# Slot lists for the experts' gathers and scatters, and a combine split over ScalarE and GpSimd

## What was changed

The route block makes, by comparisons on VectorE and matmuls of marks in bf16, two lists with one entry per slot: which row to fetch, and where to send the result. It writes the normed rows to DRAM in token order, and clears the array of results. The expert block gathers its rows by the first list and scatters its results by the second, so that results lie in token order. The qkv block and the combine block read them with plain loads. In the qkv block ScalarE scales the rows and GpSimd adds them to x; x and the rows have three buffers, the parts of q and k two. The loops of the qkv block over its eight steps are written out, but for that of TensorE, and one more release of semaphores with a barrier stands ahead of attention.

```diff
...
+        marks = r.sb("marks", [P, MARKS])
+        highs, lows, nth, line = (marks[:, lo:hi] for lo, hi in zip(MARK_AT, MARK_AT[1:]))
...
+            rows = done_dram.rearrange("(c p q) d -> c p q d", p=P, q=4)
+            per = rows.shape[0] // NBLK
+            for i in range(NBLK):
+                for c in range(i * per, (i + 1) * per):
+                    sp.dma_start(rows[c], g["zeros"][:].unsqueeze(1).to_broadcast([P, 4, D])).then_inc(cleared, 16)
+                sp.wait_ge(normed, i + 1)
+                sp.dma_start(tiles(rows_dram, i), x[:, i * TPB:(i + 1) * TPB, :]).then_inc(rows_out, 16)
+            sp.wait_ge(cleared, 16 * rows.shape[0])
+            sp.wait_ge(rows_out, 16 * NBLK)
...
-            pool.wait_ge(cleared, 16 * (NE * CAP // (4 * P)))
-
-            for j in range(TOPK):
-                pool.wait_ge(placed, j + 1)
-                for i in range(NT):
-                    nc.gpsimd.indirect_dma_start(
-                        out=slots_dram, out_offset=bass.IndirectOffsetOnAxis(ap=put[:, j, i:i + 1], axis=0),
-                        in_=x[:, i, :], in_offset=None, bounds_check=NE * CAP - 1, oob_is_err=False)\
-                        .then_inc(scattered, 16)
-            pool.wait_ge(scattered, 16 * TOPK * NT)
...
+                done(nc.vector.tensor_scalar(put[:], put[:], P - 1, None, ALU.bitwise_and))
+                done(nc.vector.tensor_copy(low[:, j], put[:]))
+                done(nc.vector.tensor_tensor(high[:, j], loc[:], low[:, j], ALU.subtract))
+
+            def mark(j, h):
+
+                own = slice(h * NP, (h + 1) * NP)
+                nc.vector.tensor_tensor(is_high[j][:, own], high[:, j, own].unsqueeze(2).to_broadcast([P, NP, SLOTT]),
+                                        highs.unsqueeze(1).to_broadcast([P, NP, SLOTT]), ALU.is_equal)\
+                    .then_inc(high_marked, 1)
+                nc.vector.tensor_tensor(is_low[j][:, own], low[:, j, own].unsqueeze(2).to_broadcast([P, NP, P]),
+                                        lows.unsqueeze(1).to_broadcast([P, NP, P]), ALU.is_equal).then_inc(low_marked, 1)
+                dve.wait_ge(high_marked, PIECES * j + h + 1)
+                nc.vector.tensor_tensor(of_slot[j][:, own, 1], is_high[j][:, own],
+                                        nth[:, j * NT + h * NP:j * NT + (h + 1) * NP].unsqueeze(2)
+                                        .to_broadcast([P, NP, SLOTT]), ALU.mult).then_inc(nth_ready, 1)
+
+            def list_slots():
+
+                dve.wait_ge(listed, 1)
+                line_ps, nth_ps = slot_ps[:, 0], slot_ps[:, 1]
+                done(nc.vector.tensor_copy(nths[:], nth_ps))
+                done(nc.vector.scalar_tensor_tensor(out=row[:], in0=nths[:], scalar=float(P), in1=line_ps,
+                                                    op0=ALU.mult, op1=ALU.add))
+                done(nc.vector.tensor_scalar(empty[:], nth_ps, 0.0, float(4 * NE * CAP), ALU.is_equal, ALU.mult))
+                done(nc.vector.tensor_scalar(second[:], nth_ps, float(NT + 1), float(TOK), ALU.is_ge, ALU.mult))
+                done(nc.vector.scalar_tensor_tensor(out=dest[:], in0=row[:], scalar=-float(P), in1=empty[:],
+                                                    op0=ALU.add, op1=ALU.add))
+                done(nc.vector.scalar_tensor_tensor(out=row[:], in0=row[:], scalar=-float(P), in1=second[:],
+                                                    op0=ALU.add, op1=ALU.subtract))
+                done(nc.vector.tensor_scalar(row[:], row[:], 0.0, None, ALU.max))
+                done(nc.vector.tensor_copy(g["fetch"][:], row[:]))
+                done(nc.vector.tensor_copy(g["send"][:], dest[:]))
...
             place_all(0)
+            for h in range(PIECES):
+                mark(0, h)
             choose(1)
             done(nc.vector.tensor_tensor(m[:], best[:, 0, :], best[:, 1, :], ALU.add))
             done(nc.vector.reciprocal(m[:], m[:]))
-            dve.wait_ge(placed, 1)
             place_all(1)
+            for h in range(PIECES):
+                mark(1, h)
+            list_slots()
...
+            for j in range(TOPK):
+                for h in range(PIECES):
+                    own = slice(h * NP, (h + 1) * NP)
+                    act.wait_ge(high_marked, PIECES * j + h + 1)
+                    nc.scalar.activation(of_slot[j][:, own, 0], is_high[j][:, own], ACT.Copy, scale=line)\
+                        .then_inc(line_ready, 1)
...
+                for h in range(PIECES):
+                    pe.wait_ge(low_marked, PIECES * j + h + 1)
+                    pe.wait_ge(nth_ready, PIECES * j + h + 1)
+                    pe.wait_ge(line_ready, PIECES * j + h + 1)
+                    for i in range(h * NP, (h + 1) * NP):
+                        ins = nc.tensor.matmul(slot_ps[:].rearrange("p a c -> p (a c)"), is_low[j][:, i, :],
+                                               of_slot[j][:, i].rearrange("p a c -> p (a c)"),
+                                               start=(j == 0 and i == 0), stop=(j == TOPK - 1 and i == NT - 1))
+            ins.then_inc(listed, 1)
...
+            def fetch(i):
+
+                on(pool, "xT_ps_ready", KD * (i - NX + 1))
+                for j in range(TPB):
+                    c = i * TPB + j
+                    nc.gpsimd.indirect_dma_start(
+                        out=x[i % NX][:, j, :], out_offset=None, in_=rows_dram,
+                        in_offset=bass.IndirectOffsetOnAxis(ap=g["fetch"][:, c:c + 1], axis=0),
+                        bounds_check=TOK - 1, oob_is_err=True).then_inc(x_in[i % NX], 16)
+
+            def send(i):
+
+                for j in range(TPB):
+                    c = i * TPB + j
+                    pool.wait_ge(s["y_ready"], c + 1)
+                    nc.gpsimd.indirect_dma_start(
+                        out=done_dram, out_offset=bass.IndirectOffsetOnAxis(ap=g["send"][:, c:c + 1], axis=0),
+                        in_=y[i % 2][:, j, :], in_offset=None, bounds_check=TOPK * TOK - 1, oob_is_err=False)\
+                        .then_inc(stored[i % 2], 16)
+
+            fetch(0)
             split(0, "w2", w2, w2s, "y_ps_ready", TPB * HPE)
-            for e in range(1, NE):
-                split(e, "w1", w1, w1s, "h_ps_ready", EM * HPE)
-                split(e, "w2", w2, w2s, "y_ps_ready", TPB * HPE)
+            fetch(1)
+            fetch(2)
+            for i in range(STEPS):
+                e = i // HPE + 1
+                if e < NE:
+                    if i % HPE == 0:
+                        split(e, "w1", w1, w1s, "h_ps_ready", EM * HPE)
+                    else:
+                        split(e, "w2", w2, w2s, "y_ps_ready", TPB * HPE)
+                if i + NX < STEPS:
+                    fetch(i + NX)
+                send(i)
...
+                if i >= NB:
+                    sp.wait_ge(stored[i % NB], 16 * (i // NB))
+                sp.dma_start(x[i % NB][:], tiles(x_in, i)).then_inc(x_loaded[i % NB], 16)
+                for j in range(TOPK):
+                    sp.dma_start(got[i % NB][:, j], tiles(done_dram, j * NBLK + i)).then_inc(fetched[i % NB], 16)
...
+            def load(i):
+                if i >= NB:
+                    sp.wait_ge(x_stored[i % NB], 16 * (i // NB))
+                    sp.wait_ge(s["ln"], LN_OPS * (i - NB + 1))
+                sp.dma_start(x[i % NB][:], tiles(x_in, i)).then_inc(x_loaded[i % NB], 16)
+                for j in range(TOPK):
+                    sp.dma_start(got[i % NB][:, j], tiles(done_dram, j * NBLK + i)).then_inc(fetched[i % NB], 16)
...
+            def combine(i):
+                pool.wait_ge(x_loaded[i % NB], 16 * (i // NB + 1))
+                for j in range(TOPK):
+                    pool.wait_ge(scaled, TOPK * i + j + 1)
+                    if j:
+                        pool.wait_ge(combined, 16 * i + 8)
+                    nc.gpsimd.tensor_tensor(x[i % NB][:], x[i % NB][:], got[i % NB][:, j], ALU.add).then_inc(combined, 8)
+
+            combine(0)
             for i in range(NBLK):
                 ln_gpsimd(nc, pool, i, mv, s)
-                if i + 2 < NBLK:
-                    fetch(i + 2)
+                if i < LAST:
+                    combine(i + 1)
...
+            for i in range(LAST):
+                ln_vector(nc, dve, i + 1, x[(i + 1) % NB], xn, stat, mv, norm_sems)
                 lows(i)
-                take_v(i, b)
+                take_v(i, i // BPB)
                 ln_low(nc, dve, i + 1, xT, xT_ps, s)
...
+            def scale(i):
+                act.wait_ge(fetched[i % NB], 16 * TOPK * (i // NB + 1))
+                for j in range(TOPK):
+                    for c in range(TPB):
+                        n = j * NT + i * TPB + c
+                        y = got[i % NB][:, j, c, :]
+                        t = nc.scalar.activation(y, y, ACT.Copy, scale=g["share"][:, n:n + 1])
+                    t.then_inc(scaled, 1)
...
+            for i in range(LAST):
+                scale(i + 1)
```

(185 more changed lines are left out.)

40 lines of the change are left out of this document (9 added, 31 removed).

## The computation

```python
logits = xf @ gate_w.T
scores = softmax(logits)
topv, topi = top_k(scores, 2)
gates = topv / sum(topv)
# loc: place of a token in its expert's list, first choices first; cap = 1024
valid = loc < cap
flat_idx = where(valid, topi * cap + loc, 0)
disp = zeros(8 * cap, 256).at[flat_idx].add(xf * valid)
h = relu(einsum('ecd,ehd->ech', disp, fc1_w) + fc1_b)
eo = einsum('ech,ehd->ecd', h, fc2_w) + fc2_b
out = sum(eo.reshape(8 * cap, 256)[flat_idx] * gates * valid, over the two choices)
x = x + 0.5 * out
```

## Baseline

| what | value |
|---|---|
| median of three executions | 3531.55 us |
| profiled execution, its own time / span of its profile | 3534.07 / 3532.3 us |
| TensorE, VectorE, ScalarE, GpSimd busy | 75, 55, 49, 39% |
| one indirect DMA's issue on GpSimd, with the gap to the next | 1.28 to 1.32 us |
| first transfer issued by the second expert block | 3038.46 us |
| DMA rate while the second route block loads and clears (2880 to 2920 us) | 317 GB/s |
| GpSimd addition of 128x1024 values (in the state-space block) | 2391 ns |

### Its profile

How to read it: one execution, slowest core, us unless ns; L and a number is a source line. 1 busy time by engine, 2 the same in 40 slices (tenths; PEclk the granted TensorE clock), 3 DMA queues, 4 the chain that set the end, 5 groups by cost and what they waited for, 6 DMA issues and landing times. The chain is left out here.

```text
span 3532.3 us, 54470 instructions
## 1 busy us (share of the span) xinstructions
PE 2661.1 (75%) x20433; PEld 2178.8 (62%) x20496; DVE 1926.6 (55%) x3112; ACT 1719.7 (49%) x3174; POOL 1378.0 (39%) x744
## 2 busy tenths in 40 slices
PE   0598957888888887982499984558888872499980
PEld 0497825666666666972388874446666662488880
DVE  8753318888888895543233325546666652233323
ACT  1343428888989984420244431235555530244430
POOL 7110019888988881114522325200000004522327
PEclk9798979999999998985699996789999975799995
DMA  6111642223333121132233225665555542232225
GB/s 230 50 47 54 207 93 65 55 75 85 86 74 83 39 50 66 43 133 88 95 99 94 75 86 176 204 141 108 109 115 109 105 150 87 94 99 82 79 80 178
DMA packets 288926, 352.13 MB, mean 100 GB/s; under 512 B 29733, under 2 KB 230222, under 8 KB 286004
## 3 DMA queue, kind: packets, MB, share of 16 engines
q1 hardware_dynamic: 272708, 313.62, 32.9%
q0 software_dynamic: 12288, 31.60, 2.8%
q10 hardware_dynamic: 3696, 3.67, 0.3%
HBM read 234.11 MB, written 116.40 MB: 99 GB/s over the span
## 5 line engine op out<-in xcount | busy, mean ns | idle before, releaser
L909 POOL TENSOR_TENSOR mam_dBu<-mam_Bq,mam_dtu 128x1024 f32<-128x1024 f32 x256 | 604.3, 2391 | 39.7 <-DVE mam_h L1070 21.7
L1070 DVE TENSOR_TENSOR_SCAN mam_h<-mam_dA_ps,mam_h_last,mam_dBu 128x512 f32<-128x512 f32 x384 | 466.1, 1264 | 63.4 <-ACT mam_dA_ps L969 44.4
L1167 PE MATMUL mam_hT_ps<-g_ident,mam_h 128*128 128x128 f32 x2048 | 331.8, 298 | 74.9 <-ACT mam_hT L982 72.2
L969 ACT ACTIVATE mam_dA_ps<-mam_dt,g_neg_A 128x512 f32<-128x512 f32 x512 | 364.7, 712 | 21.2 <-DVE mam_h L1070 19.6
L1167 PEld LDWEIGHTS mam_hT_ps<-g_ident,mam_h 128*128 128x128 f32 x2048 | 273.4, 196 | 164.7 <-ACT mam_hT L982 118.9
L1610 ACT ACTIVATE expert_hid_high<-expert_h_ps,expert_b 128x512 fp32r<-128x512 f32 x256 | 176.5, 689 | 366.9 <-PE expert_h_ps L95 344.3
L982 ACT COPY mam_hT<-mam_hT_ps 128x512 f32<-128x512 f32 x512 | 307.6, 602 | 63.0 <-PE mam_hT_ps L1167 62.7
L99 DVE TENSOR_TENSOR expert_hid_low<-expert_h_ps,expert_hid_high 128x512 fp32r<-128x512 f32 x256 | 177.1, 692 | 233.9 <-ACT expert_h_ps L1610 233.9
L2205 ACT ACTIVATE att_probs<-att_S_ps,att_shift 128x256 f32<-128x256 f32 x512 | 201.0, 475 | 190.2 <-DVE att_shift L2113 188.4
L93 PE MATMUL expert_y_ps<-expert_w_high,expert_hid_high 128*128 128x256 f32 x1024 | 287.1, 280 | 0.0
L94 PE MATMUL expert_y_ps<-expert_w_high,expert_hid_low 128*128 128x256 f32 x1024 | 284.6, 278 | 0.0
(11 more groups left out here) (295 smaller groups left out, 6698.0 us busy)
## 6 DMA issues: line engine op xcount, KB each, us to landing
mam_Bq<-bc_T SPq DMA_DIRECT2D x32, 1024.0 KB, 12.7
att_Kw<-k_parts SPq DMA_DIRECT2D x128, 256.0 KB, 4.8
proj_T<-inp_o SPq DMA_DIRECT2D x16, 1024.0 KB, 6.9
slots<-g_zeros SPq DMA_DIRECT2D x32, 512.0 KB, 7.8
expert_w<-in_fc_T_dram SPq DMA_DIRECT2D x16, 1024.0 KB, 6.7
expert_x<-slots SPq DMA_DIRECT2D x32, 512.0 KB, 4.9
expert_w<-in_fc_dram SPq DMA_DIRECT2D x16, 1024.0 KB, 9.2
done<-expert_y SPq DMA_DIRECT2D x32, 512.0 KB, 3.2
```

The source lines that it names most:

```text
L909: nc.gpsimd.tensor_tensor(dBu[b // 2 % NB][:], Bq[q][:, m:m + 2, :], dtu[:, k:k + 1, :].to_broadcast([P, 2, BLK]), ALU.mult)\
L969: nc.scalar.activation(dA_ps[b % NA][:], dt[c % 2][:, k, :], ACT.Exp, scale=g["neg_A"][:, k, st:st + 1]).then_inc(s["dA_ready"], 1)
L1070: nc.vector.tensor_tensor_scan(h[U % NH][:, m, :], dA_ps[b % NA][:], dBu[b // 2 % NB][:, m % 2, :], first, ALU.mult, ALU.add).then_inc(s[" ...
L1167: t = nc.tensor.transpose(hT_ps[e % NP][:, j * P:(j + 1) * P], flat[:, tile * QS + j::NTB], g["ident"][:])
```

## Expected

TensorE was taken to bound the kernel only in the expert stages among the four places changed. Savings of 94 (route) + 35 (combine) + 30 (qkv) = 159 us, less 2 us for a barrier, gave 3374 us, range 3335 to 3415.

## Measured

Change in run time: -5.5%.

The changed kernel takes 3333.33 us (median of four, 3332.84 to 3335.83) against 3529.24 us for the kernel before in the same runs (four, 3524.32 to 3533.88): a ratio of 0.9447, 95% interval 0.943 to 0.9463, or 196 us less. The forecast was 3374 us, with a range that ended at 3335: the gain was foreseen at 157 us and is a quarter larger.

The account below looks back on a forecast made before the run.

Parts of the forecast that it names:

- The route blocks: Two route blocks: the end comes from VectorE instead of 64 GpSimd scatters; about 47 us saved each time, 94 us in all.
- the first gathers: Start of the stage after each route block: the first block's four gathers cost about 2 us more than one load.
- the marking of the slots: Route blocks, on VectorE: comparisons and a product over 2048 + 4096 + 2048 elements, an estimated 10.9 us per choice.
- The 3 us put down for the matmuls: End of each route block, after the second choice: some 3 us of matmuls.
- 3 us for the small operations: End of each route block: 3 us of small operations, the stage ending near 2989.
- The expert blocks: Two expert blocks: indirect transfers add 10 us of GpSimd to a 25 us step, gathers run ahead; no change expected.
- The feared hold-up on GpSimd: Expert blocks: sends and gathers delay weights' splits, 10 us on 32 steps, 330 us, about 3700 us; chance of slower 0.03.
- The combine block: Combine block: 64 gathers in 96 us become plain loads, 17 MB at about 310 GB/s; about 60 us remain, 35 saved.
- The qkv block: qkv block: scaling, two GpSimd additions and norm stay ahead of VectorE; each step 21 to about 18 us, 30 us saved.

## Looking back

### Why the gain was larger than predicted

**The main cause.** Of the 201 us between the two traces, 144 come from 128 scatters and 64 gathers, of 128 rows each, that GpSimd issued one after the other in stages where TensorE had little or nothing to do. In the two route blocks this gave 104 us: the kernel before issued a scatter every 1.28 us, and the next stage waited for the last one. With half of the scatters left out it took 84.6 us less, 1.32 us for each. In the combine block it gave 40 us: the starts of the 64 gathers spread over 84 of its 93 us (3440.2 to 3524.4). Of the rest, 29 us come from the qkv block and 26 us from the buffers of x in the expert blocks, both below. With the two reading blocks of the change alone, qkv and combine, the kernel before took 69.2 us less. The gathers and scatters that replace them also go through GpSimd, but in the expert blocks, under 374 us of TensorE's work each, where GpSimd had been busy only 123 of 404 us. The trace shows a scatter of the kernel before as 0.97 us on GpSimd, and its rows land 2.4 us after the issue (medians). The Trainium skill, page "Perfetto Trace Analysis", section "DMA Instruction — SWDGE (GPSIMD)", says that the shown end of such an instruction is that of writing descriptors and not of moving the data; the trace agrees.

**The route blocks: the mechanism held, the size was low.** The forecast let the stage end 49 us earlier and gave 2 us back for the first gathers, 47 us each; the traces show 51.8 and 52.0 us. The term that was mis-sized is the marking of the slots: estimated at 10.9 us for each choice, it took 9.0 us. Over the two choices that is 3.8 of the 5 us. The estimate scaled a 128x512 operation (0.682 us) to 8192 elements, 1.33 ns for each, but the comparisons of 1024 elements ran at 1.20 ns (1.23 us) and those of 2048 at 1.12 ns (2.29 us): the longer the operation, the less for each element. The 3 us put down for the matmuls and 3 us for the small operations, which no row of the kernel before shows, were 2.0 us of waiting and 2.7 us. From its first transfer to its first product the next stage took 13.3 us instead of 10.6, 2.7 us more where 2 were allowed.

**The expert blocks: this step failed.** The prediction read TensorE as busy 374 of 404 us, took the block as bound by it and expected no change; the two blocks gained 26 us. It did not ask what the other 30 us were: 13 us lay ahead of the first transposes (3032 to 3045.12), and of the rest TensorE stood still for x 11.8 us after the first step, in six waits: x had one buffer, and its load stood in one queue behind a store that waits for the step's results and, before each new expert, two loads of weights and two of biases. This is the part of that queue's timeline ahead of one such wait (kernel before):

```profile
3112.77 0.36 SPq L1511 DMA_DIRECT2D done<-expert_y  x1
3113.17 0.51 SPq L1491 DMA_DIRECT2D expert_w<-in_fc_T_dram  x1
3113.72 1.00 SPq L1495 DMA_DIRECT2D expert_w<-in_fc_dram  x1
3114.77 0.92 SPq L1499 DMA_DIRECT2D expert_b<-in_b_dram  x1
3115.73 0.65 SPq L1503 DMA_DIRECT2D expert_b<-in_b_dram  x1
3116.43 0.52 SPq L1507 DMA_DIRECT2D expert_x<-slots  x1
```

TensorE then waited 2.78 us, until 3126.05. The change brought three buffers and loads that run ahead, which the prediction named, but only as a reason why nothing would get worse. With three buffers put alone into the kernel before, still with plain loads, it took 25.9 us less, and the two expert blocks of the change gained 10.0 + 16.1 us. Without this step's error the forecast would have been 3348 us, 15 us above the measured time; the route blocks gained 10 us more than forecast and the combine block 5.

**The feared hold-up on GpSimd did not come.** The strongest way to be slower was that transfers would delay the splitting of weights, at some 10 us on each of 32 steps, about 330 us. GpSimd's busy time in the second expert block rose from 122.5 to 253.5 us, but a sum of work is not a wait: it stayed below the block's 387 us, and TensorE waited for x only once, at the start.

**The combine block: mechanism right, size a little low.** Forecast 60 us from 17 MB at about 310 GB/s and some 5 us around it, measured 52.6 us at 323 GB/s with 0.96 of the transfer time used: 17 MB at that rate take 52.6 us, and the 5 us around it were not there. VectorE's 26.8 us of work fit under it. The gathers of the kernel before had moved the same bytes at 180 GB/s. The buffers of x (four in place of two) and the queue of the stores changed along with the loads and were not tried apart; that the gathers set the time before is read from their 64 starts over 84 of 93 us. The Trainium skill, page "DMA: Bandwidth & Descriptors", section "SWDGE vs HWDGE vs iDMA", puts plain transfers on the queues of SyncE and ScalarE and irregular ones on GpSimd. Both kernels are built so, and no run here put the same transfers on the other queue. It paid here to put the results into token order while they are written, so that the reader needs nothing irregular.

**The qkv block: the number held, its reason did not.** The forecast was 18 us for each of the block's eight steps and 30 us saved; the trace gives 17.6 us and 29.2 us, some 21 of them between the first transpose and the last. The reason given was that ScalarE's scaling and two GpSimd additions stand ahead of VectorE in each step. With these moved back to VectorE the kernel took 5.5 us less, and a step still took 16.7 us, with VectorE now waiting 39.9 us for the same rows. So the number was met in part by luck, and the split over ScalarE and GpSimd brings nothing here and costs some 5.5 us.

The gain lies with the plain loads and the buffers, which were not tried apart. The traces point at the buffers more than at the gathers. In the kernel before VectorE waited for gathered rows once, 12.6 us, but seven times, 38.5 us in all, for x, which had one buffer. ScalarE waited 73.4 us for the stores of the parts of q and k, which had one buffer too; with two that wait is gone. This is its group of copies, before and after, with the idle time ahead of it behind the second bar:

```profile
L1895 ACT CAST qkv_high<-qkv_qk_ps 128x512 fp32r<-128x512 f32 x32 | 18.7, 595 | 73.4 <-DMA q_parts<-qkv_high 45.3 <-DMA k_parts<-qkv_low 28.1
...
L1955 ACT CAST qkv_high<-qkv_qk_ps 128x512 fp32r<-128x512 f32 x32 | 18.6, 594 | 0.0
```

### What to carry to other kernels

An indirect transfer of 128 rows cost about 1.3 us of issue, whatever waited for it: move it from a stage that waits for it to one that another engine fills, and turn the index around (a list by slot in place of a list by token) where that is what it takes. When an engine is busy 93% of a stage, ask of the other 7% which wait ends it, above all when the change touches buffers or the order of a queue; the list of that engine's waits shows 11.8 us here. And when a change has several parts, take each out in turn: one of them may pay nothing, as the split of the additions did here.

### What was not expected of the hardware

In the second expert block two short waits of TensorE cost more than themselves. After the wait of 2.78 us the granted clock was 0.93 over the 25 us around it, so part of that stretch ran at the lower of the two levels (0.50, 1.2 GHz, against 2.4 GHz): eight transposes took 1.97 us, where eight before had taken 1.03 us without a wait. After a wait of 1.89 us (until 3175.74) it fell again, and products that take 0.28 us took 0.41 us up to 3180. Columns of the first two lines are start, duration, engine, line and operation; the lines of the windows have the columns of the windows above (kernel before):

```profile
3100.35 1.03 PE L1556 MATMUL expert_xT_ps<-g_ident,expert_x 128*128 128x128 f32 x8
3126.05 1.97 PE L1556 MATMUL expert_xT_ps<-g_ident,expert_x 128*128 128x128 f32 x8 [2.78 <-DMA expert_x<-slots]
```

```profile
3124.00:3149.00 25.00, 22.95 (x144) 21.22 (x145) 7.24 (x12) 8.61 (x15) 13.24 (x4) 0.93 0.16 49
...
3174.00:3199.00 25.00, 23.26 (x147) 21.51 (x148) 7.74 (x14) 9.65 (x17) 13.22 (x4) 0.93 0.16 50
```

A short wait does not always do this. Two more waits of 1.9 us, in the same block, left the clock at 1.00 in the 25 us around them (3249 to 3274 and 3349 to 3374). In the first expert block six waits of the same kind, 9.3 us in all and none over 1.7 us, left it at 1.00 in every window of 25 us from 1750 to 2100, and that block gained 10.0 us. What decides between the two was not tried. The second expert block gained 16.1 us: 11.8 us of waits and twice 0.07 x 25 = 1.75 us of clock make an estimated 15.3 us. With three buffers put alone into the kernel before, these waits are gone, and the clock is at 1.00 in every 25 us from 3059 to 3384.
